# Forward transform of a spectral tower: column products issued per channel half, each after its own transpose

## The chip, the cores and the metric

One core of a Trainium2 chip runs the whole program. The metric is device microseconds (us) of one execution, as the median over several executions; lower is better. Beside TensorE (PE), VectorE (DVE), ScalarE (ACT), GpSimd (POOL) and the sync engine's DMA queue (SP), which issues every large transfer, work with their own instruction streams and meet only at semaphores.

## What is computed

The input is 128 images of 64 x 64 with 3 channels. They pass a four-layer spectral tower; its output goes on to a recurrent attention block and to a gated expert block, which are small here. One layer of the tower is, cut to what matters:

```python
def _spectral_conv(h, w1, w2):
    xf = jnp.fft.rfft2(h)
    top = jnp.einsum('bixy,ioxy->boxy', xf[:, :, :M1, :M2], w1)
    bot = jnp.einsum('bixy,ioxy->boxy', xf[:, :, -M1:, :M2], w2)
    ...
    return jnp.fft.irfft2(of, s=(h.shape[-2], h.shape[-1]))

for l in range(LAYERS):
    sc = _spectral_conv(h, w1r[l] + 1j * w1i[l], w2r[l] + 1j * w2i[l])
    pw = jnp.einsum('bihw,oi->bohw', h, pw_w[l]) + pw_b[l][None, :, None, None]
    y = sc + pw
    ...  # batch norm over images and pixels
    h = jax.nn.gelu(y, approximate=False)
```

Only 32 rows and 16 columns of frequencies are kept, so the transforms are done as matrix products with small tables of cosines and sines, in fp32.

## The kernel before, in words

Two images, 64 channels each, fill the 128 partitions; such a pair is the unit of work, and there are 64 pairs per layer. A layer has three stages: A, the forward transform (`a_phase` on every engine); B, the products with the spectral weights, mode by mode (`b_phase`, L737 on PE); C, the inverse transform with the pointwise product (`c_phase`, L761, L768, L785, L797), which also gathers the statistics of the norm. Layer 0 has a shorter stage A: since its input has 3 channels, it transforms only four packed pairs. So stage A runs 64 pairs in each of layers 1 to 3, and 4 pairs at the start: 196 in all.

Stage A for one pair, "a slot", is a pipeline over all engines:

1. SP loads the pair from DRAM (`arena<-field`, L493, 2048 KB) into one of two buffers `a_y`.
2. ACT applies norm and GELU in four quarters (L1257) into `a_x`.
3. DVE transposes each quarter in 32 x 32 blocks into `a_hT` (L1581, four of 128x1024), each raising `a_t1`.
4. PE makes the **row products** (L704): 64 matmuls of 256 columns per slot, 32x32 tiles of the array, a quarter `q` of 16 matmuls when `a_t1` has reached `q + 1`. They fill PSUM banks 0 to 3; banks 0 and 1 hold channel half 0, banks 2 and 3 channel half 1.
5. DVE transposes each channel half from PSUM into its half of `a_g` (L1595, two of 128x1024), each raising `a_t2`. Both wait for the end of the last quarter of the row products of their half.
6. PE makes the **column products** (L688): 16 matmuls of 512 columns, tiles of 64 rows by 32 columns of the array, into banks 4 and 5. Row half `b` of the array is the image, column group `j = 2 * part + ch` is the real or imaginary part and the channel half. The two rounds `r = 0, 1` accumulate, so each of the eight tiles gets two matmuls.
7. DVE transposes the result (L1588, two of 128x512) into `a_f2`, and SP stores it (`spectra<-arena`, L501, 512 KB).

Each fp32 matmul shows as two records in the trace. The order on the engines is written out by hand in `slot` (PE) and `a_slot` (DVE), with the steps of two pairs interleaved by `staggered` (L380 to L387). In slot `it`, DVE does: four L1581 of `it`, two L1588 of `it - 1`, two L1595 of `it`. PE does: column products of `it - 1`, then row products of `it`. PE waits for both L1595 of `it - 1` at once:

```python
if prev:
    pe.wait_ge(*a_t2.at(it - 1, 2))
    pe.sem_inc(pe_waits, 1)
    for r in range(2):
        for part in range(2):
            for ch in range(2):
                j = 2 * part + ch
                for b in range(2):
```

SP's load of pair `it + 2` waits for the GELU of `it` (L492 to L493) and is queued in order with the stores, each of which waits for its L1588.

Of the kernel before, what the change touches and what calls it, by code (L numbers as in the profile page):

```python
# [172 lines left out]
def build(nc, B, ins, consts, out, spectra, products, field, x_spectra):  # L173
# [7 lines left out]
    with ctx:  # L181
# [20 lines left out]
        cs = {k: cst[:, o:o + wd] for k, (o, wd) in offs.items()}  # L202
# [12 lines left out]
        a_y1, a_x0, a_g, a_f20, a_f21, a_hT, a_x1 = area(0, HW, HW, 2048, 1024, 1024, HW, HW)  # L215
# [51 lines left out]
        ps = ctx.enter_context(nc.psum_tensor("ps", [128, 8, BANK], F32))  # L267
# [3 lines left out]
        pe_waits = ctx.enter_context(nc.semaphore("pe_waits"))  # L271
# [13 lines left out]
        a_t1 = sem("a_t1", 4, 4, "vector")  # L285
        a_f1m = [sem(f"a_f1m{g}") for g in range(4)]
        a_t2 = sem("a_t2", 2, 2, "vector")
        a_f2m = [sem(f"a_f2m{b}") for b in range(2)]
# [53 lines left out]
        HALF = [slice(0, 64), slice(64, 128)]  # L342
# [329 lines left out]
        def _(pe):  # L672
# [3 lines left out]
            def a_phase(base, count, exchanged):  # L676
                def slot(p, buf, prev, cur):
                    it = base + p
                    if prev:
                        pe.wait_ge(*a_t2.at(it - 1, 2))  # L680
                        pe.sem_inc(pe_waits, 1)
                        for r in range(2):
                            for part in range(2):
                                for ch in range(2):
                                    j = 2 * part + ch
                                    for b in range(2):
                                        o = 64 * r + 32 * part
                                        mm = pe.matmul(ps[32 * j:32 * j + 32, 4 + b, :], cs["row_fwd"][HALF[b], o:o + 32],  # L688
                                                       a_g[HALF[b], 1024 * ch + 512 * r:1024 * ch + 512 * r + 512], start=(r == 0), stop=(r == 1))
                                        if r == 1 and j == 3:  # L690
                                            mm.then_inc(a_f2m[b].sem, 1)
                    if cur:
                        for q in range(4):
                            if q == 0:
                                pe.wait_ge(*a_t2.at(it - 1))
                            pe.wait_ge(*a_t1.at(it, q + 1))
                            pe.sem_inc(pe_waits, 1)
                            for wh in range(2):
                                for hh in range(2):
                                    for g in range(4):  # L700
                                        b, ch = (g // 2) ^ (hh * exchanged), g % 2
                                        j = 2 * b + hh
                                        o = 2048 * wh + 512 * q + 256 * hh
                                        mm = pe.matmul(ps[32 * j:32 * j + 32, 2 * ch + q // 2, 256 * (q % 2):256 * (q % 2) + 256],  # L704
                                                       cs["col_fwd"][32 * g:32 * g + 32, 32 * wh:32 * wh + 32],
                                                       a_hT[32 * g:32 * g + 32, o:o + 256], start=(wh == 0), stop=(wh == 1))
                                        if q == 3 and wh == 1 and hh == 1:
                                            mm.then_inc(a_f1m[g].sem, 1)
                staggered(pe, count, slot)

            a_phase(0, XT, 0)
# [2 lines left out]
            with pe.Fori(0, XN // 2) as j:  # L714
                for u in range(2):
                    it = 2 * j + u
# [145 lines left out]
            with pe.Fori(0, TURNS) as turn:  # L862
# [45 lines left out]
                for l in range(2):  # L908
# [3 lines left out]
                    for hp, col in image_blocks:  # L912
                        mm = pe.matmul(ps[hp, 4 * l + 0, col], t["mix_v"][hp, col], bd['W_v'][hp, hp], start=True, stop=True)
# [10 lines left out]
                for l in range(2):  # L924
                    t = tiles[l]
                    pe.wait_ge(*step("log_decay", turn, l))
                    for c in range(4):
                        mm = pe.transpose(ps[:, 4 * l + 3, 128 * c:128 * c + 128], t["log_decay"][:, 128 * c:128 * c + 128], cs["ident"])
                    mm.then_inc(*mark("w_turn", l))
                for l in range(2):  # L930
                    t = tiles[l]
                    pe.wait_ge(*step("wT", turn, l))
                    for c in range(4):
                        mm = pe.matmul(ps[:, 4 * l, 128 * c:128 * c + 128], t["log_decay_turned"][:, 128 * c:128 * c + 128], cs['cumulate'], start=True, stop=True)
# [5 lines left out]
                for l in range(2):  # L940
# [3 lines left out]
                    for hp, col in image_blocks:  # L944
                        mm = pe.matmul(ps[hp, 4 * l + 2, col], t["b_decayed"][hp, col], t["kk_decayed"][hp, col], start=True, stop=True)
                    mm.then_inc(*mark("p_nt", l))
                for l in range(2):
                    t = tiles[l]
                    for hp, col in image_blocks:
                        mm = pe.matmul(ps[hp, 4 * l + 3, col], t["kk_decayed"][hp, col], t["b_decayed"][hp, col], start=True, stop=True)  # L950
                    mm.then_inc(*mark("p_n", l))
                for l in range(2):
# [3 lines left out]
                    for hp, col in image_blocks:  # L956
                        mm = pe.matmul(ps[hp, 4 * l + 0, col], t["k_decayed"][hp, col], t["kk_decayed"][hp, col], start=True, stop=True)
                    mm.then_inc(*mark("p_mt", l))
                for l in range(2):
# [3 lines left out]
                    for hp, col in image_blocks:  # L963
                        mm = pe.matmul(ps[hp, 4 * l + 1, col], t["b_decayed"][hp, col], t["r_decayed"][hp, col], start=True, stop=True)
                    mm.then_inc(*mark("p_ab", l))
                for l in range(2):
# [3 lines left out]
                    for hp, col in image_blocks:  # L970
                        mm = pe.matmul(ps[hp, 4 * l + 2, col], t["k_decayed"][hp, col], t["r_decayed"][hp, col], start=True, stop=True)
                    mm.then_inc(*mark("p_ak", l))
                for l in range(2):
# [3 lines left out]
                    for hp, col in image_blocks:  # L977
                        mm = pe.matmul(ps[hp, 4 * l + 3, col], t["M_turned"][hp, col], t["v_turned"][hp, col], start=True, stop=True)
                    mm.then_inc(*mark("p_mv", l))
                for l in range(2):  # L980
# [3 lines left out]
                    for hp, col in image_blocks:  # L984
                        mm = pe.matmul(ps[hp, 4 * l + 0, col], t["N_join"][hp, col], t["X"][hp, col], start=True, stop=True)
                    mm.then_inc(*mark("q1_m", l))
                for l in range(2):
# [3 lines left out]
                    for hp, col in image_blocks:  # L991
                        mm = pe.matmul(ps[hp, 4 * l + 1, col], t["X_turned"][hp, col], t["Q"][hp, col], start=True, stop=True)
                    mm.then_inc(*mark("x1_m", l))
                for l in range(2):
                    t = tiles[l]
                    for hp, col in image_blocks:
                        mm = pe.matmul(ps[hp, 4 * l + 2, col], t["Q"][hp, col], t["X_turned"][hp, col], start=True, stop=True)
                    mm.then_inc(*mark("t1_m", l))
                for l in range(2):
# [3 lines left out]
                    for hp, col in image_blocks:  # L1003
                        mm = pe.matmul(ps[hp, 4 * l + 0, col], t["N_join"][hp, col], t["X"][hp, col], start=True, stop=True)
                    mm.then_inc(*mark("q2_m", l))
                for l in range(2):
# [3 lines left out]
                    for hp, col in image_blocks:  # L1010
                        mm = pe.matmul(ps[hp, 4 * l + 1, col], t["X_turned"][hp, col], t["Q"][hp, col], start=True, stop=True)
                    mm.then_inc(*mark("x2_m", l))
                for l in range(2):
                    t = tiles[l]
                    for hp, col in image_blocks:
                        mm = pe.matmul(ps[hp, 4 * l + 2, col], t["Q"][hp, col], t["X_turned"][hp, col], start=True, stop=True)
                    mm.then_inc(*mark("t2_m", l))
                for l in range(2):
# [3 lines left out]
                    for hp, col in image_blocks:  # L1022
                        mm = pe.matmul(ps[hp, 4 * l + 0, col], t["N_join"][hp, col], t["X"][hp, col], start=True, stop=True)
                    mm.then_inc(*mark("q3_m", l))
                for l in range(2):
# [3 lines left out]
                    for hp, col in image_blocks:  # L1029
                        mm = pe.matmul(ps[hp, 4 * l + 1, col], t["X_turned"][hp, col], t["Q"][hp, col], start=True, stop=True)  # L1030
                    mm.then_inc(*mark("x3_m", l))
                for l in range(2):
                    t = tiles[l]
                    for hp, col in image_blocks:
                        mm = pe.matmul(ps[hp, 4 * l + 2, col], t["Q"][hp, col], t["X_turned"][hp, col], start=True, stop=True)
                    mm.then_inc(*mark("t3_m", l))
                for l in range(2):
# [3 lines left out]
                    for hp, col in image_blocks:  # L1041
                        mm = pe.matmul(ps[hp, 4 * l + 0, col], t["N_join"][hp, col], t["X"][hp, col], start=True, stop=True)
                    mm.then_inc(*mark("q4_m", l))
                for l in range(2):
# [3 lines left out]
                    for hp, col in image_blocks:  # L1048
                        mm = pe.matmul(ps[hp, 4 * l + 1, col], t["X_turned"][hp, col], t["Q"][hp, col], start=True, stop=True)
# [99 lines left out]
                for l in range(2):  # L1149
                    t = tiles[l]  # L1150
                    for c in range(4):
                        o = (0 * 4 + c) * 128
# [20 lines left out]
                for l in range(2):  # L1173
                    t = tiles[l]
                    pe.wait_ge(*step("w0", turn, l))
                    for c in range(4):
                        o = (1 * 4 + c) * 128
# [957 lines left out]
```

## Time and profile before

| | us |
|---|---|
| median of 3 runs | 8247.71 (8246.43 to 8249.52) |
| the profiled execution's own time | 8246.58 |
| its span | 8244.6 |
| PE busy in the span | 6615.5 (80%) |
| DVE busy | 4840.9 (59%) |
| ACT busy | 4338.0 (53%) |

The line of a record is that of kernel.py; a group of records names what is written and read (`ps` is PSUM, `arena` the large buffer of SBUF). "Idle before" is the time in which the engine stood still just ahead of the group, with what ended it. PE busy counts overlapping matmuls once; PEclk is the clock granted to TensorE as a share of its full rate. Where two products of different tiles of the array are in flight together, their records overlap.

### The profile page before, as it was taken

Reading aid. Unit: us, or ns where it says so; the run is one execution under the profiler, and the core shown is the slowest. Engines: PE = TensorE matmul, PEld = TensorE weight load, DVE = VectorE, ACT = ScalarE, POOL = GpSimd, SP = SyncE. Lnnn points to the kernel's source line nnn. Section 1 sums busy time; section 2 is a strip of 40 time slices with the busy share of each in tenths; the row PEclk is TensorE's granted clock in tenths of the full one; section 3 lists DMA queues with packets and bytes.
Section 4 is the critical chain, followed back from the end, with each engine's and each line's share of the span. In section 5 each row is a group of like instructions: output and inputs, shape, how many; then the busy total and the mean of one; then the engine's idle time right before and its main releaser. Section 6 shows DMA issues by size and latency. Waiting matters only on the chain.

```text
span 8244.6 us, 327023 instructions
## 1 busy us (share of the span) xinstructions
PE 6615.5 (80%) x142381; PEld 4190.8 (51%) x142381; DVE 4840.9 (59%) x6940; ACT 4338.0 (53%) x4449; POOL 492.7 (6%) x271
## 2 busy tenths in 40 slices
PE   7789977769888867778888777688888899986666
PEld 3777753338666533367566433385665333324444
DVE  1137778871677778833777788616777222225555
ACT  4136654431577744412777544316776788863333
POOL 0320000004000000022000000140000000000000
PEclk8899988889999988889999888899999999998888
DMA  5967778779899978788999878798999333330000
GB/s 202 313 241 274 273 256 270 271 247 328 320 378 382 383 254 268 267 280 294 388 381 377 318 267 270 250 319 340 378 381 377 133 142 142 142 107 4 4 4 4
DMA packets 476221, 2109.15 MB, mean 256 GB/s; under 512 B 63776, under 2 KB 261280, under 8 KB 379040
## 3 DMA queue, kind: packets, MB, share of 16 engines
q1 hardware_dynamic: 476064, 2106.71, 70.3%
q8 instruction: 141, 2.31, 0.1%
q14 instruction: 16, 0.13, 0.0%
HBM read 1295.00 MB, written 809.50 MB: 255 GB/s over the span
## 4 chain that ended last, share of the span: by engine, by line
issue 66%; PE 18%; POOL 5%; DMA 4%; ACT 4%; DVE 2%; ACTq 0%; SPq 0%; POOLq 0%; DVEq 0%
PE ps L837 5%; DMA arena<-field 4%; POOL arena L664 3%; POOL arena L663 2%; PE ps L761 2%; PE ps L846 2%; ACT arena L1250 2%; ACT arena L1333 1%; PE ps L768 1%; DVE arena L1688 1%; PE ps L853 1%; PE ps L785 1%; ACT arena L1312 0%; PE ps L737 0%; PE ps L1100 0%
## 5 line engine op out<-in xcount | busy, mean ns | idle before, releaser
L1250 ACT ACTIVATE arena<-arena,norm 128x1024 f32<-128x1024 f32 x1024 | 1225.5, 1234 | 466.6 <-DMA arena<-field 465.3
L1257 ACT ACTIVATE arena<-arena,norm 128x1024 f32<-128x1024 f32 x784 | 908.8, 1230 | 948.1 <-DMA arena<-field 932.0
L1312 ACT ACTIVATE arena<-ps,small 128x1024 f32<-128x1024 f32 x1024 | 1082.1, 1107 | 570.8 <-PE ps L768 517.6
L1628 DVE BATCH_NORM_STATS2 stats_ax<-arena 128x512 f32 (+1 forms) x2048 | 1262.2, 679 | 196.5 <-ACT arena L1312 196.3
L737 PE MATMUL ps<-arena 128*128 128x128 f32 x4096 | 904.6, 389 | 179.3 <-DMA arena<-spectra 90.1
L768 PEld LDWEIGHTS ps<-cst,arena 32*64 32x64 f32 x65536 | 796.8, 133 | 447.9 <-issue 392.3
L688 PE MATMUL ps<-arena,cst 64*32 64x512 f32 x6272 | 589.3, 875 | 539.5 <-DVE arena L1595 539.5
L761 PE MATMUL ps<-arena,pw 64*64 64x512 f32 x6144 | 814.6, 634 | 255.0 <-ACT arena L1312 245.8
L737 PEld LDWEIGHTS ps<-arena 128*128 128x128 f32 x4096 | 898.0, 312 | 190.1 <-issue 189.9
L1581 DVE STREAM_TRANSPOSE arena<-arena 128x1024 f32<-128x1024 f32 x784 | 914.0, 1225 | 22.7 <-ACT arena L1257 22.7
L768 PE MATMUL ps<-cst,arena 32*64 32x64 f32 x65536 | 846.0, 235 | 44.5 <-issue 44.5
L704 PE MATMUL ps<-arena,cst 32*32 32x256 f32 x25088 | 803.3, 404 | 36.4 <-DVE arena L1581 18.2
L1612 DVE COPY arena<-ps 128x512 f32<-128x512 f32 x256 | 175.5, 691 | 1064.6 <-PE ps L737 861.3
L704 PEld LDWEIGHTS ps<-arena,cst 32*32 32x32 f32 x25088 | 478.8, 113 | 552.3 <-issue 411.9
L405 DVE COPY arena<-ps 128x512 f32<-128x512 f32 x768 | 477.7, 684 | 458.1 <-PE ps L785 457.9
L1638 DVE COPY arena<-ps 128x512 f32<-128x512 f32 x1024 | 633.5, 680 | 156.4 <-PE ps L797 156.4
L1296 ACT ACTIVATE arena<-ps 128x512 f32<-128x512 f32 x256 | 151.6, 597 | 999.2 <-PE ps L737 849.9
L1595 DVE STREAM_TRANSPOSE arena<-ps 128x1024 f32<-128x1024 f32 x392 | 466.9, 1230 | 320.6 <-PE ps L704 320.6
L1333 ACT ACTIVATE arena<-ps,fc1b 128x1024 f32<-128x1024 f32 x512 | 553.5, 1108 | 126.5 <-PE ps L837 126.5
L1672 DVE COPY arena<-ps 128x512 f32<-128x512 f32 x256 | 177.1, 692 | 728.4 <-PE ps L846 728.4
L785 PE MATMUL ps<-cst,arena 64*64 64x128 f32 x16384 | 517.6, 275 | 50.0 <-DMA arena<-products 46.3
L837 PE MATMUL ps<-arena,fc 64*128 64x512 f32 x2048 | 520.6, 624 | 32.0 <-ACT arena L1333 25.6
(321 smaller groups left out, 5856.2 us busy)
## 6 DMA issues: line engine op xcount, KB each, us to landing
arena<-field SPq DMA_DIRECT2D x448, 2048.0 KB, 9.0
field<-arena SPq DMA_DIRECT2D x256, 2048.0 KB, 12.5
arena<-spectra SPq DMA_DIRECT2D x32, 4096.0 KB, 16.7
products<-arena SPq DMA_DIRECT2D x128, 1024.0 KB, 6.2
arena<-products SPq DMA_DIRECT2D x256, 512.0 KB, 12.6
spectra<-arena SPq DMA_DIRECT2D x192, 512.0 KB, 3.9
spectra<-arena SPq DMA_DIRECT2D x16, 2048.0 KB, 7.1
arena<-in_wr SPq DMA_DIRECT2D x64, 512.0 KB, 7.2
```

The source lines that it names most:

```text
L704: mm = pe.matmul(ps[32 * j:32 * j + 32, 2 * ch + q // 2, 256 * (q % 2):256 * (q % 2) + 256], cs["col_fwd"][32 * g:32 * g + 32, 32 * wh:32 ...
L737: mm = pe.matmul(ps[0:B, 4 * (v % 2) + n, i * 128:i * 128 + 128], dv[:, v % 4, y], wv[:, y], start=True, stop=True)
L761: pe.matmul(ps[HALF[b ^ (r % 2 * now)], 4 + r, :], pw[HALF[of], 0, 64 * of:64 * of + 64], c_y[buf][HALF[of], n * BANK:(n + 1) * BANK], sta ...
L768: mm = pe.matmul(ps[HALF[b ^ (r % 2 * now)], 4 + r, k * 64:k * 64 + 64], c_gt[buf][32 * r:32 * r + 32, o + 64 * b:o + 64 * b + 64], cs["co ...
L837: pe.matmul(ps[:, 2 * (n % 3) + b, :], fc1[HALF[b], :], hv[HALF[b]], start=True, stop=True).then_inc(f_hid[b].sem, 1)
L1250: act.activation(v, v, func, bias=norm[:, 1:2], scale=norm[:, 0:1]).then_inc(s_h.sem, 1)
L1257: act.activation(a_x[buf][:, cols], a_y[buf][:, cols], func, bias=norm[:, 1:2], scale=norm[:, 0:1]).then_inc(a_h.sem, 1)
L1312: act.activation(c_o[1 - buf][:, o:o + 2 * BANK], ps[:, bank:bank + 2, :].rearrange("p a b -> p (a b)"), ACT.Identity, bias=layer_bias).th ...
L1333: act.activation(f_g[:, o:o + 2 * BANK], ps[:, bank:bank + 2, :].rearrange("p a b -> p (a b)"), ACT.Gelu, bias=fc1b[:, 0:1]).then_inc(f_ge ...
L1581: dve.transpose(dst, a_x[buf][:, 1024 * q:1024 * q + 1024]).then_inc(a_t1.sem, 1)
L1628: dve.bn_stats(stats[:, (p - 1) * 8 + n, :], c_o[1 - buf][:, n * BANK:(n + 1) * BANK]).then_inc(c_bn.sem, 1)
L1638: dve.tensor_copy(c_gt[buf][:, n * BANK:(n + 1) * BANK], ps[:, n, :]).then_inc(c_gte.sem, 1)
```

## The change

The body of the column products becomes a function `columns(ch)` that waits for the transpose of its own channel half (`a_t2` at 1 or at 2) and issues the eight matmuls of that half; it is called for half 0 and then for half 1. The row products become `rows(q)` and are otherwise as they were.

```diff
-                    if prev:
-                        pe.wait_ge(*a_t2.at(it - 1, 2))
+                    def columns(ch):
+                        pe.wait_ge(*a_t2.at(it - 1, ch + 1))
                         pe.sem_inc(pe_waits, 1)
                         for r in range(2):
                             for part in range(2):
-                                for ch in range(2):
-                                    j = 2 * part + ch
-                                    for b in range(2):
+                                j = 2 * part + ch
+                                for b in range(2):
...
+                    if prev:
+                        columns(0)
+                        columns(1)
                     if cur:
                         for q in range(4):
...
+                            rows(q)
```

On PE, from the first pass through the loop body of stage A, the column products (L688, L687 in the changed kernel) and the start of the row products (L704, L703) stand like this before; `a_t2` is raised by the transposes L1595, `a_t1` by L1581:

```order
L688 MATMUL ps<-arena,cst 32x512 [waits a_t2]
L688 MATMUL ps<-arena,cst 32x512 x15
L704 MATMUL ps<-arena,cst 32x256 [waits a_t2,a_t1]
L704 MATMUL ps<-arena,cst 32x256 x15
L704 MATMUL ps<-arena,cst 32x256 [waits a_t1]
```

and in the changed kernel like this:

```order
L687 MATMUL ps<-arena,cst 32x512 [waits a_t2]
L687 MATMUL ps<-arena,cst 32x512 x7
L687 MATMUL ps<-arena,cst 32x512 [waits a_t2]
L687 MATMUL ps<-arena,cst 32x512 x7
L703 MATMUL ps<-arena,cst 32x256 [waits a_t2,a_t1]
L703 MATMUL ps<-arena,cst 32x256 x15
```

What moved: one block of 16 matmuls behind one wait became two blocks of 8, each behind its own. No instruction is added to PE but the second wait and its count. DVE, which PE waits for, keeps its order; in the same loop body it reads, before and after alike but for line numbers:

```order
L1581 STREAM_TRANSPOSE arena<-arena 128x8x2x2x32 [waits a_h] x4
L1588 STREAM_TRANSPOSE arena<-ps 128x16x8x4 [waits x_st0,a_f2m0]
L1588 STREAM_TRANSPOSE arena<-ps 128x16x8x4 [waits a_f2m1]
L1595 STREAM_TRANSPOSE arena<-ps 128x16x2x2x16 [waits a_f1m2,a_f1m0]
L1595 STREAM_TRANSPOSE arena<-ps 128x16x2x2x16 [waits a_f1m3,a_f1m1]
```

Nothing moved there.

## Rows read from the trace of the kernel before

**Rows 1.** The page, part 2: PE clock in 40 slices of the span.
```profile
PEclk8899988889999988889999888899999999998888
```

**Rows 2.** Three stretches, stage A of layers 1 to 3: busy us by engine, PEclk, DMA share, GB/s.
```profile
core 0: us, PE busy (x) PEld busy (x) DVE busy (x) ACT busy (x) POOL busy (x), PEclk, DMA share, GB/s
1200.00:1820.00 620.00, 444.15 (x10144) 199.52 (x10128) 515.45 (x506) 290.37 (x251) 0.00 (x0) 0.85 0.78 263
2945.00:3560.00 615.00, 440.35 (x10080) 197.70 (x10072) 513.89 (x503) 290.71 (x251) 0.00 (x0) 0.85 0.78 264
4684.00:5300.00 616.00, 439.92 (x10080) 197.87 (x10080) 516.13 (x506) 287.67 (x248) 0.00 (x0) 0.85 0.78 262
```

**Rows 3.** Waits in 1230 to 1800 us (stage A of layer 1): total, times, longest.
```profile
ACT arena L1257 <- DMA arena<-field: 301.4, 59, 6.0
PE ps L688 <- DVE arena L1595: 159.7, 58, 2.8
DVE arena L1595 <- PE ps L704: 94.3, 59, 1.9
```

**Rows 4.** Groups of instructions, 1230 to 1800 us: busy, mean ns, idle before.
```profile
L1581 DVE STREAM_TRANSPOSE arena<-arena 128x1024 f32<-128x1024 f32 x232 | 270.5, 1224 | 0.0
L1595 DVE STREAM_TRANSPOSE arena<-ps 128x1024 f32<-128x1024 f32 x118 | 140.5, 1230 | 94.3 <-PE ps L704 94.3
L1588 DVE STREAM_TRANSPOSE arena<-ps 128x512 f32<-128x512 f32 x118 | 74.7, 670 | 0.0
```

**Rows 5.** Timeline: one usual slot and one short one, then the next slot's start.
```profile
1272.53 2.38 DVE L1595 STREAM_TRANSPOSE arena<-ps 128x1024 f32<-128x1024 f32 x2 [1.76 <-PE ps L704]
1275.06 2.58 PE L688 MATMUL ps<-arena,cst 64*32 64x512 f32 x32 [2.77 <-DVE arena L1595]
1277.56 4.68 PE L704 MATMUL ps<-arena,cst 32*32 32x256 f32 x128
...
1282.48 2.38 DVE L1595 STREAM_TRANSPOSE arena<-ps 128x1024 f32<-128x1024 f32 x2 [1.76 <-PE ps L704]
1284.79 4.82 DVE L1581 STREAM_TRANSPOSE arena<-arena 128x1024 f32<-128x1024 f32 x4
1285.01 1.95 PE L688 MATMUL ps<-arena,cst 64*32 64x512 f32 x32 [2.77 <-DVE arena L1595]
1286.89 3.96 PE L704 MATMUL ps<-arena,cst 32*32 32x256 f32 x128
1289.54 1.26 DVE L1588 STREAM_TRANSPOSE arena<-ps 128x512 f32<-128x512 f32 x2
1291.05 2.38 DVE L1595 STREAM_TRANSPOSE arena<-ps 128x1024 f32<-128x1024 f32 x2 [0.25 <-PE ps L704]
```

**Rows 6.** Timeline: the first and the last L1595 of layer 1's stage A.
```profile
1202.52 2.38 DVE L1595 STREAM_TRANSPOSE arena<-ps 128x1024 f32<-128x1024 f32 x2 [3.00 <-PE ps L704]
1818.52 2.38 DVE L1595 STREAM_TRANSPOSE arena<-ps 128x1024 f32<-128x1024 f32 x2 [1.78 <-PE ps L704]
```

**Rows 7.** Timeline: column and row products of a slot whose column products ran slowest.
```profile
1205.05 3.37 PE L688 MATMUL ps<-arena,cst 64*32 64x512 f32 x32 [2.75 <-DVE arena L1595]
1208.35 3.68 PE L704 MATMUL ps<-arena,cst 32*32 32x256 f32 x128
```

**Rows 8.** Stretches around the short slot: the two in it, and the one after.
```profile
1286.50:1289.90 3.40, 3.37 (x117) 1.86 (x112) 3.40 (x4) 0.00 (x0) 0.00 (x0) 1.00 0.91 386
1289.90:1293.30 3.40, 0.95 (x32) 0.40 (x22) 3.15 (x4) 2.36 (x3) 0.00 (x0) 1.00 0.39 111
1293.30:1296.70 3.40, 3.12 (x32) 0.76 (x32) 3.40 (x4) 2.28 (x3) 0.00 (x0) 0.50 1.09 303
```

**Rows 9.** Stage C of layer 1: a stretch, and the timeline inside it.
```profile
2505.00:2520.00 15.00, 12.79 (x423) 8.73 (x416) 11.55 (x20) 10.30 (x10) 0.00 (x0) 1.00 0.99 410
...
2513.45 2.09 PE L761 MATMUL ps<-arena,pw 64*64 64x512 f32 x16 [2.21 <-ACT arena L1312]
```

**Rows 10.** DMA in 1230 to 1800 us: issues, KB each, median us to landing.
```profile
arena<-field SPq DMA_DIRECT2D x58, 2048.0 KB, 8.8
spectra<-arena SPq DMA_DIRECT2D x59, 512.0 KB, 3.9
```

More of the change, by code:

```diff
@@ L683, in slot @@
                             for part in range(2):
-                                for ch in range(2):
-                                    j = 2 * part + ch
-                                    for b in range(2):
[L687 to L691, printed above, removed]
+                                j = 2 * part + ch
@@ new lines, in columns @@
+                                for b in range(2):
+                                    o = 64 * r + 32 * part
+                                    mm = pe.matmul(ps[32 * j:32 * j + 32, 4 + b, :], cs["row_fwd"][HALF[b], o:o + 32],
+                                                   a_g[HALF[b], 1024 * ch + 512 * r:1024 * ch + 512 * r + 512], start=(r == 0), stop=(r == 1))
+                                    if r == 1 and j == 3:
+                                        mm.then_inc(a_f2m[b].sem, 1)
@@ new lines, in rows @@
+                    def rows(q):
+                        if q == 0:
+                            pe.wait_ge(*a_t2.at(it - 1))
+                        pe.wait_ge(*a_t1.at(it, q + 1))
+                        pe.sem_inc(pe_waits, 1)
+                        for wh in range(2):
+                            for hh in range(2):
+                                for g in range(4):
+                                    b, ch = (g // 2) ^ (hh * exchanged), g % 2
+                                    j = 2 * b + hh
+                                    o = 2048 * wh + 512 * q + 256 * hh
+                                    mm = pe.matmul(ps[32 * j:32 * j + 32, 2 * ch + q // 2, 256 * (q % 2):256 * (q % 2) + 256],
+                                                   cs["col_fwd"][32 * g:32 * g + 32, 32 * wh:32 * wh + 32],
+                                                   a_hT[32 * g:32 * g + 32, o:o + 256], start=(wh == 0), stop=(wh == 1))
+                                    if q == 3 and wh == 1 and hh == 1:
+                                        mm.then_inc(a_f1m[g].sem, 1)
@@ L692, in slot @@
+                    if prev:
+                        columns(0)
+                        columns(1)
                     if cur:
                         for q in range(4):
[L694 to L708, printed above, removed]
```

## The prediction

> **What bounds the kernel now.** I read the page's clock line first, then one row per stretch of the three full stages A, then the waits in one of them, then its groups of instructions, and last the timeline slot by slot. In the clock line [rows 1] the reader is to see four dips to 8, the stages A: TensorE is granted less there than in stages C. The stretches [rows 2] say how much: 0.85 of full rate in each of the three stages, with DVE busy 83% and PE busy 72% of the time. The clock has two levels, 1.2 and 2.4 GHz, so 0.85 means that 30% of the time is spent at 1.2 GHz. The three stages take about 1850 us together, 22% of the span, and the change touches nothing else.
>
> The waits [rows 3] show that the largest wait, ACT for its load (301.4 us), holds up nobody: DVE's quarter transposes have no idle time before them at all [rows 4]. The two others form one loop. PE waits for DVE's pair of transposes L1595 (2.75 us per slot), and L1595 waits for PE's row products (94.3 us over 59 slots, 1.60 us each). DVE is never otherwise idle: its own work is 270.5 / 58 + 140.5 / 59 + 74.7 / 59, about 8.3 us per slot [rows 4]. So a slot lasts DVE's 8.3 us plus what PE is late.
>
> The timeline [rows 5] shows two kinds of slot, counted from one L1595 to the next. The usual one takes 1282.48 - 1272.53 = 9.95 us, with 1.76 us of DVE idle at its end. The short one takes 1291.05 - 1282.48 = 8.57 us, with 0.25 us. From the first to the last L1595 of a stage there are 63 slots in 1818.52 - 1202.52 = 616.0 us, 9.78 us in the mean [rows 6]: one slot in seven or eight is short. What differs between the kinds is not work but clock. In the short slot the column products take 1.88 us up to the row products (1285.01 to 1286.89); in the slowest they take 3.30 us (1205.05 to 1208.35) [rows 5, 7]. The short slot has 1.00 all through; its products end, PE is idle for 2.73 us while DVE runs the two L1595, and the next column products run at 0.50, which is 1.2 GHz [rows 8]. So PE's idle time between its row products and the next column products is paid twice: as time, and as half rate after it. In stage C, where the longest idle shown is 2.21 us, the clock stays at 1.00 [rows 9].
>
> **The change, part by part.**
>
> *The earlier start.* The two L1595 take 2.38 us together and 1.23 us each, so the first ends about 1.15 to 1.25 us after it starts, and PE needs 0.15 us more (1282.48 + 2.38 to 1285.01). Column products of half 0 now start about 1.38 us after the pair's start instead of 2.53 us. PE's idle time there falls from 2.75 to about 1.6 us.
>
> *Half the array.* This speaks against the change. Before, the eight matmuls of a round sit on eight different tiles (four column groups by two row halves). In each half of the change there are only four tiles, each with four records to run after each other. Does a set of four tiles cost as much as a set of eight? L761 has four tiles and 16 records and takes 2.09 us; L688 has eight tiles and 32 records and takes 1.95 us at full clock [rows 5, 9]. So it does: a set costs about 0.43 us whether it fills four tiles or eight (1.95 less a last latency of some 0.2, over four sets). Each half is then four sets, 1.72 us, the same as all of the column products before. Two bounds follow. If half 1, on its own column groups, runs beside half 0, it starts when its transpose is done, at 2.53 us, and ends as before: rows start 4.41 us into the slot. If the halves run one after the other, columns end at 1.38 + 8 x 0.43 = 4.82 us, and the row products start at about 4.98 us.
>
> The Trainium skill ("TensorE: Matmul & The Clock Gate", Part 3, "The mechanism") says that matmuls start and end strictly in program order. By it half 1 starts only behind half 0's last record, and the slot would be the 8.80 us of the next paragraph; no run here has shown it yet, and its "TensorEngine Tiling" page (Key properties) has different tiles execute in parallel, which would give the 8.57 us.
>
> *The row products.* They need a quarter transpose L1581 each. In the short slot the fourth ends at 1284.79 + 4.82 = 1289.61, 7.13 us into the slot, the row products end at 8.37 us (1286.89 + 3.96) and the next L1595 starts 0.20 us later. With columns beside each other this stays: 8.57 us. One after the other: 4.98 us plus the 3.62 us of row products without a pause (from 3.68 us in a slot where nothing held them [rows 7], the quarters being long there) plus 0.20 gives 8.80 us. DVE itself is done at 8.39 us (7.13 + 1.26 for L1588), so both are near DVE's own limit.
>
> *The clock.* If PE's idle time of 1.6 us no longer brings the half rate, every slot is of the short kind. I take this as likely: the idle left is below the 2.21 us that stage C bears at 1.00 and well below the 2.73 us that is followed by 0.50 [rows 8, 9]. This is the real gain of the change; the earlier start by itself gives next to nothing at full clock, as the column products take twice the sets.
>
> *What is added.* One wait and one count on PE per slot. From DVE's end to PE's start there are 0.15 us; exposed in all 192 slots that would be 29 us, and it can't be below nothing. I take 0, since half 0's sets still run when half 1's wait is passed. PE now reads one half of `a_g` while DVE writes the other. No row has the two together; L1581 beside full-rate column products takes 4.82 us for four against 4.66 us in the mean, so I put up to 0.1 us on L1595, and nothing as the other end.
>
> *The sum.* Between 8.57 and 8.80 us, with a little of the 0.1 us, I take 8.72 us: nearer to the second, since half 0's eight matmuls stand ahead of half 1's in one queue. The gain is 9.78 - 8.72 = 1.06 us in 3 x 63 slots, 200 us, and 1.2 us in each of the three slots between the four pairs at the program's start, 4 us. The profiled execution at 8246.6 us becomes 8042.6; the median of the runs stands 1.1 us above it, so about 8044, said as **8045 us**. Next in line behind PE is DVE itself: 8.3 us of work per slot leaves 0.4 us to win.
>
> **What stays hidden.** Loads: DMA share 0.78 at 9.78 us per slot is 7.6 us of full share [rows 2], under 8.72 us; ACT's four GELU quarters wait 5 us per slot for loads and have nobody waiting. The store and the next load leave after L1588, earlier by what the slot shrinks.
>
> **The rivals.**
>
> *A, slower: the clock still falls and the halves run one after the other.* The mechanism: with four tiles in use the array looks half idle, so the half rate comes as often as now, while the column products have twice the sets to run at it. Price: the 8.80 us slot, with 30% of it (rather 3.1 us) at half rate, loses half of that, 1.55 us, to 10.35 us: 0.57 us more than 9.78, times 189, 108 us, so about 8355 us. Were all sets at half rate, the slot would be 1.38 + 6.88 + 0.16 + 3.62 + 0.20 = 12.24 us and the time 8710 us. It decides from a slot above 9.78 us, that is from 1 us of half-rate loss on. Against it: the idle time that the loss follows shrinks by over a third. Chance 0.12.
>
> *B, no change: the clock still falls, and the halves do overlap.* Then half 1 ends as all columns did, and slots stay at 9.95 us with few short ones: 8245 us, give or take 15. The same comes out if half 0 doesn't start before the second transpose's end but overlaps fully, so that the change doesn't do what it says. Against it: the row of order has a wait of its own for each block. Chance 0.07.
>
> *C, faster but less: the loads become the bound.* At 8.72 us the DMA share would be 0.87. A load lands in 8.8 us [rows 10], and ACT needs 4.7 us after it before its buffer is free: 13.5 us for two slots, against 17.4 available. It would need loads of 12.5 us to bind. If DMA holds a slot at 9.1 us, the gain is 0.68 x 189, 128 us: 8118 us. Chance 0.08.
>
> **How the numbers follow.** Forecast 0.70, A 0.12, B 0.07, C 0.08, and 0.03 for a surprise on the fast side (slots at DVE's 8.4 us: 8245 - 1.38 x 192, 7980). The forecast's own range is 8.57 to 8.95 us per slot, 8015 to 8090. The range for 8 in 10 takes in C and slots that lose the clock now and then: 8005 to 8140. It leaves out A and B. A measurement of this kernel tells 0.2%, some 16 us, from no change. Faster by more: 0.70 + 0.08 + 0.03 = 0.81; within: 0.06; slower: 0.13, A and the upper edge of B.
>
> **What would show it.** Right: PEclk in the stages A at 0.97 or more; PE's wait for L1595 about 1.6 us per slot; idle before L1595 at 0.2 to 0.5 us; 63 slots in about 549 us. The halves' question is read from the time between the first column product and the first row product: 3.0 us if they overlap, 3.6 us if not. Wrong: PEclk at 0.85 or lower with slots near 10 us or above (A, B), or idle before L1581 with ACT or DMA behind it (C).

## The result, and the profile after

| | before | changed |
|---|---|---|
| median, us | 8247.07 (8238.0 to 8249.52, 4 runs) | 7997.03 (7990.47 to 8005.82, 4 runs) |
| ratio | | 0.9699, 95% interval 0.9683 to 0.9716 |
| profiled execution, its own time | 8246.58 | 7990.47 |
| its span | 8244.6 | 7988.5 |

The change makes the kernel 250 us faster, 3.0%. I had forecast 8045 us with a range from 8005 to 8140, so the sign was right, the gain of 202 us was too small, and the time fell 8 us below the range.

The clock line of the page (part 2) answers to [rows 1]. The runs of 8 that marked the stages A are gone. Single slices still show 8, two of them where the second and the third stage A begin, and the 8 at both ends stays.

```profile
PEclk8899999999999989989999899989998999988888
```

Stretches over the stages A of layers 1 to 3 in the changed kernel, which answer to [rows 2] (busy us by engine, PEclk, DMA share, GB/s; the first runs some 20 us past its stage's end):

```profile
1200.00:1760.00 560.00, 434.15 (x10183) 213.00 (x10162) 515.07 (x508) 291.39 (x251) 7.44 (x4) 0.98 0.90 302
2870.00:3400.00 530.00, 427.55 (x10019) 208.97 (x10000) 507.79 (x501) 286.83 (x247) 0.00 (x0) 0.99 0.89 302
4530.00:5060.00 530.00, 424.42 (x9952) 208.06 (x9952) 507.19 (x500) 284.32 (x245) 0.00 (x0) 1.00 0.89 301
```

PE's granted clock went from 0.85 to 0.98, 0.99 and 1.00, and DVE's busy share from 83% to 96% (507.79 of 530 in the second). DMA share rose from 0.78 to 0.89, while the same transfers pass in less time.

The groups of instructions of the changed kernel in 1230 to 1760 us, for [rows 4] (busy, mean ns, idle before):

```profile
L1587 DVE STREAM_TRANSPOSE arena<-arena 128x1024 f32<-128x1024 f32 x240 | 277.4, 1228 | 0.0
L687 PE MATMUL ps<-arena,cst 64*32 64x512 f32 x1952 | 186.2, 593 | 97.4 <-DVE arena L1601 97.4
L1601 DVE STREAM_TRANSPOSE arena<-ps 128x1024 f32<-128x1024 f32 x122 | 145.4, 1230 | 16.7 <-PE ps L703 16.7
L1594 DVE STREAM_TRANSPOSE arena<-ps 128x512 f32<-128x512 f32 x122 | 78.6, 692 | 2.2 <-PE ps L687 2.2
```

DVE's idle time before L1601 is 16.7 / 61, 0.27 us per slot, where it was 1.60 us. The mean record of the column products is 593 ns; it was 871 ns in the same stage before. PE still waits 97.4 / 61, 1.60 us per slot, for the first of the two transposes.

Two consecutive slots of the changed kernel, for [rows 5], and the first and last L1601 of the stage, for [rows 6] (start, length, engine, line, count, idle before):

```profile
1201.97 2.39 DVE L1601 STREAM_TRANSPOSE arena<-ps 128x1024 f32<-128x1024 f32 x2 [2.13 <-PE ps L703]
...
1256.34 2.38 DVE L1601 STREAM_TRANSPOSE arena<-ps 128x1024 f32<-128x1024 f32 x2 [0.25 <-PE ps L703]
1257.71 0.18 PEld L687 LDWEIGHTS ps<-arena,cst 64*32 64x32 f32 x8 [2.05 <-issue]
1257.74 3.05 PE L687 MATMUL ps<-arena,cst 64*32 64x512 f32 x32 [1.60 <-DVE arena L1601]
1258.17 0.15 PEld L687 LDWEIGHTS ps<-arena,cst 64*32 64x32 f32 x4 [0.28 <-issue]
1258.60 0.42 PEld L687 LDWEIGHTS ps<-arena,cst 64*32 64x32 f32 x12 [0.28 <-issue]
1258.65 4.59 DVE L1587 STREAM_TRANSPOSE arena<-arena 128x1024 f32<-128x1024 f32 x4
...
1260.72 3.76 PE L703 MATMUL ps<-arena,cst 32*32 32x256 f32 x128
1263.17 1.27 DVE L1594 STREAM_TRANSPOSE arena<-ps 128x512 f32<-128x512 f32 x2
...
1264.68 2.38 DVE L1601 STREAM_TRANSPOSE arena<-ps 128x1024 f32<-128x1024 f32 x2 [0.25 <-PE ps L703]
...
1733.44 2.38 DVE L1601 STREAM_TRANSPOSE arena<-ps 128x1024 f32<-128x1024 f32 x2 [0.25 <-PE ps L703]
```

Three readings. A slot takes 1264.68 - 1256.34 = 8.34 us, shorter than even the short slot before (8.57). The stage's 63 slots take 1733.44 - 1201.97 = 531.5 us, 8.44 us in the mean, 84.5 us less than 616.0. The other two stages go from 615.2 to 531.8 us and from 614.0 to 530.4 us. That makes 251.5 us together, nearly all of the 256 us by which the span fell. And the column products take 2.98 us up to the row products (1257.74 to 1260.72). Eight sets of 0.43 us (a set is one record on each of the tiles that a block uses) one after the other would need 3.44 us. The weight loads show why they don't: four come for half 0 at 1258.17, but twelve within 0.42 us from 1258.60, four for half 0 and already eight for half 1, released by the second transpose that ends 2.38 us into the slot. So half 1 starts beside the last of half 0 and ends as if it were alone.

The clock still falls now and then. Of the 189 slots 184 take less than 9 us, where it was 26 before; each stage has one or two longer ones near its start. In this one PE stands still for 2.15 us amid the row products, for nothing that the profile shows, and the column products after it take 4.40 us up to the row products (1222.97 to 1227.37), at a PEclk of 0.50:

```profile
1220.25 1.44 PE L703 MATMUL ps<-arena,cst 32*32 32x256 f32 x17 [2.15 <-issue]
1222.97 4.47 PE L687 MATMUL ps<-arena,cst 64*32 64x512 f32 x32 [1.28 <-DVE arena L1601]
...
1221.00:1224.00 3.00, 1.72 (x17) 0.43 (x12) 2.43 (x3) 2.37 (x3) 0.00 (x0) 0.50 1.15 297
```

### The profile page after: what moved, and what is told of

Read it like the earlier page. It is cut to its first block, busy times and chain, and to the rows that moved or that the text cites. A ratio compares the mean times of both kernels' runs of the same rounds, so it can differ in the third digit from the quotient of the medians.

```text
span 7988.5 us, 327405 instructions
## 1 busy us (share of the span) xinstructions
PE 6577.1 (82%) x142381; PEld 4228.3 (53%) x142381; DVE 4832.7 (60%) x6940; ACT 4343.7 (54%) x4449; POOL 492.7 (6%) x271
## 3 DMA queue, kind: packets, MB, share of 16 engines
q8 instruction: 142, 2.33, 0.1%
## 4 chain that ended last, share of the span: by engine, by line
issue 65%; PE 19%; POOL 5%; DMA 5%; ACT 4%; DVE 2%; ACTq 0%; SPq 0%; POOLq 0%; DVEq 0%
PE ps L843 5%; DMA arena<-field 4%; POOL arena L664 3%; POOL arena L663 2%; PE ps L767 2%; PE ps L852 2%; ACT arena L1256 2%; PE ps L774 1%; ACT arena L1339 1%; DVE arena L1694 1%; PE ps L859 1%; PE ps L791 1%; ACT arena L1318 0%; PE ps L743 0%; PE ps L880 0%
## 5 line engine op out<-in xcount | busy, mean ns | idle before, releaser
L687 PE MATMUL ps<-arena,cst 64*32 64x512 f32 x6272 | 603.6, 601 | 312.2 <-DVE arena L1601 312.2
L703 PE MATMUL ps<-arena,cst 32*32 32x256 f32 x25088 | 754.6, 380 | 44.5 <-issue 26.2
L703 PEld LDWEIGHTS ps<-arena,cst 32*32 32x32 f32 x25088 | 466.2, 105 | 400.7 <-issue 280.2
L663 POOL TENSOR_TENSOR arena<-zero,arena 64x1024 f32<-64x1024 f32 x128 | 241.9, 1890 | 4751.2 <-DMA arena<-in_wi 4751.2
## 6 DMA issues: line engine op xcount, KB each, us to landing
arena<-spectra SPq DMA_DIRECT2D x32, 4096.0 KB, 16.7
```

## The experiments

Each kernel was compared with the kernel before, run on the same chip. That took 8241.67 us for the kernels with 512 and 128 filler columns and for the two in which both halves wait for both transposes, and 8246.23 us for the other four. "Filler" is one more matmul per slot, put behind the row products, on constants:

```diff
                     if cur:
                         for q in range(4):
...
+                    if cur:
+                        pe.matmul(ps[:, 6, 0:512], cs["ident"], cst[:, 0:512], start=True, stop=True)
```

It needs no data of the slot and writes to a PSUM bank that stage A doesn't use. It gives PE something to do where it idles, and starts nothing earlier.

### Was it the clock, or the earlier start?

The kernel before with this filler of 512 columns:

> The kernel before, and after the row products of each slot of stage A one more matmul of 128 x 128 weights on 512 constant columns into PSUM bank 6, which nobody reads there (about 0.9 us at full clock; it adds work and changes no result). Theory C (the clock): what the change gained is that PE's idle time between row products and column products fell from 2.75 to 1.60 us and no longer brings the half rate. Then this kernel, which starts no column product earlier but has PE idle for only about 1.8 us, gets PEclk 0.97 or more in the stages A, slots of 8.57 to 8.70 us in place of 9.78, and 8030 to 8060 us in all. Theory S (the earlier start by itself): the gain came from half 0 starting 1.13 us earlier. Then this kernel stays at 8240 to 8260 us, or is slower by the added work.

Measured: 8040.98 us (8034.1 to 8042.92), ratio 0.9749, interval 0.9732 to 0.9765. 201 us of the change's 250 us come with no edit to the column products at all. A stretch and one slot of this kernel:

```profile
1230.00:1760.00 530.00, 418.86 (x9778) 190.52 (x9762) 509.75 (x485) 273.34 (x236) 0.00 (x0) 1.00 0.89 291
...
1308.78 2.38 DVE L1597 STREAM_TRANSPOSE arena<-ps 128x1024 f32<-128x1024 f32 x2 [0.25 <-PE ps L704]
1311.09 4.96 DVE L1583 STREAM_TRANSPOSE arena<-arena 128x1024 f32<-128x1024 f32 x4
1311.31 1.95 PE L688 MATMUL ps<-arena,cst 64*32 64x512 f32 x32 [1.67 <-DVE arena L1597]
1313.19 4.09 PE L704 MATMUL ps<-arena,cst 32*32 32x256 f32 x128
...
1317.48 1.25 DVE L1597 STREAM_TRANSPOSE arena<-ps 128x1024 f32<-128x1024 f32 x1 [0.26 <-PE ps L704]
```

The clock is 1.00, PE idles 1.67 us, and the column products still start 2.53 us into the slot (1308.78 to 1311.31). The slot is 8.70 us. Its three stages A take 195 us less than before, where the change takes 251.5 us off them. Theory S, the earlier start by itself, falls.

### How much idle time?

> As the kernel with 512 constant columns, with 128 (about 0.3 us), so that PE is idle for about 2.4 us. If the clock hangs on how long PE idles, this lies between the kernel before (2.75 us) and that with 512 columns (1.8 us): theory C expects part of the short slots, 8100 to 8220 us; theory S expects 8245 us, no change.

Measured: 8242.93 us, ratio 1.0, interval 0.9988 to 1.0012, where 8100 to 8220 was expected. Theory C's interpolation was a miss.

> The kernel before with an added matmul of 256 constant columns in each slot. With 128 columns PE idled for 2.33 us per slot and nothing changed; with 512 columns it idled for 1.67 us and the clock stayed up. Here it idles for about 2.1 us. Theory C expects a value between 8041 and 8243 us; if the step is sharp, it is one of the two within 20 us.

Measured: 8188.31 us, ratio 0.9931, interval 0.9909 to 0.9954: between the two, nearer to the lesser dose, and neither of them within 20 us. The waits of PE for DVE's transposes in 1230 to 1760 us, first with 128 columns, then with 256 (total, times, longest):

```profile
PE ps L688 <- DVE arena L1597: 128.3, 55, 2.4
```

```profile
PE ps L688 <- DVE arena L1597: 116.7, 55, 2.1
```

| filler columns | PE idle per slot, us | PEclk | slots under 9 us, of 189 | median, us |
|---|---|---|---|---|
| none (1230 to 1800) | 2.75 | 0.85 | 26 | 8241.67 |
| 128 | 2.33 | 0.85 | 29 | 8242.93 |
| 256 | 2.12 | 0.87 | 72 | 8188.31 |
| 512 | 1.67 | 1.00 | 186 | 8040.98 |

PE idle and PEclk are those of layer 1's stage A; the slots are those of all three stages. The clock does not follow the idle time in proportion. Shortening it from 2.75 to 2.33 us bought nothing; at 2.12 us the gain is 58 us against that run's own kernel before (8246.23 us), and at 1.67 us it is 201 us. In each of these kernels nearly all slots are of one of two kinds, short (under 9 us) or long (most near 9.95 us), and the filler changes how many are short. The idle time alone does not say how many: with 256 columns PE idles for 2.12 us per slot in layer 1 and in layer 2 (116.7 / 55 and 124.8 / 59), but 17 of 63 slots are short in the one and 35 in the other. PEclk in layer 2 is 0.92:

```profile
2960.00:3520.00 560.00, 428.83 (x9866) 200.31 (x9850) 503.91 (x486) 273.73 (x236) 0.00 (x0) 0.92 0.82 275
```

The change, at 1.60 us, lies on the good side. A filler shortens the idle time and adds matmul work at once, so these runs don't tell the two apart. The next kernel does: its slot has the same matmuls as that of the change.

### The order of issue without the earlier start

```diff
                     def columns(ch):
-                        pe.wait_ge(*a_t2.at(it - 1, ch + 1))
+                        pe.wait_ge(*a_t2.at(it - 1, 2))
```

> The changed kernel, but both halves wait for both transposes, so that only the order of issue of the change is left, and no earlier start. PE idles 2.75 us as before. Theory C: the clock falls as before (PEclk 0.85) and the column products take more sets of four tiles: if half 1 can start when half 0 has two of its four sets behind it, six sets instead of four, at partly half rate 1 to 1.5 us more per slot, slots near 10.3 to 11 us, 8350 to 8480 us. Theory S: slots lose just the earlier start, and are 9.5 to 9.95 us (8200 to 8250 us).

Measured: 8290.82 us (8274.73 to 8297.71), ratio 1.0047, interval 1.0029 to 1.0065. Slower than before, so theory S's 8200 to 8250 us fails, but by less than theory C's 8350 to 8480 us, which fails too. The only difference to the changed kernel is one number in one wait, and it is worth 294 us. One slot and a stretch of this kernel:

```profile
1312.37 2.38 DVE L1601 STREAM_TRANSPOSE arena<-ps 128x1024 f32<-128x1024 f32 x2 [2.01 <-PE ps L703]
1314.90 2.93 PE L687 MATMUL ps<-arena,cst 64*32 64x512 f32 x32 [2.76 <-DVE arena L1601]
1317.76 4.47 PE L703 MATMUL ps<-arena,cst 32*32 32x256 f32 x128
1322.46 2.38 DVE L1601 STREAM_TRANSPOSE arena<-ps 128x1024 f32<-128x1024 f32 x2 [2.01 <-PE ps L703]
...
1230.00:1760.00 530.00, 383.10 (x8536) 192.81 (x8520) 429.27 (x426) 248.35 (x215) 0.00 (x0) 0.84 0.80 263
```

PE idles 2.76 us, the clock is 0.84 and the slot 10.09 us, against 9.95 before; in the mean over the stage it is 9.95 against 9.78 us. So with the matmuls of the change but PE's old idle time, the clock is down again. And the sets of four do not cost the 1 to 1.5 us per slot that the expectation gave them.

With the filler of 512 columns on top:

> The same with the added matmul of 512 constant columns: order of issue of the change, no earlier start, clock held up. It measures how far the halves overlap when both may start at once: from the first column product to the first row product 1.9 us if all eight tiles run together (slots 8.6 us), 2.7 us if half 1 starts after two of half 0's four sets (slots near 9.0 to 9.2 us, total near 8110 to 8140 us), 3.6 us if they run one after the other (slots 9.8 us, total 8250 us).

Measured: 8002.26 us (7995.98 to 8008.54), ratio 0.9704, interval 0.9683 to 0.9724: as fast as the change itself, with no column product started earlier (2.53 us into the slot, 1308.77 to 1311.30). One slot:

```profile
1308.77 2.38 DVE L1603 STREAM_TRANSPOSE arena<-ps 128x1024 f32<-128x1024 f32 x2 [0.33 <-PE ps L703]
1311.08 4.67 DVE L1589 STREAM_TRANSPOSE arena<-arena 128x1024 f32<-128x1024 f32 x4
1311.30 2.09 PE L687 MATMUL ps<-arena,cst 64*32 64x512 f32 x32 [1.69 <-DVE arena L1603]
1313.32 3.68 PE L703 MATMUL ps<-arena,cst 32*32 32x256 f32 x128
...
1317.22 1.25 DVE L1603 STREAM_TRANSPOSE arena<-ps 128x1024 f32<-128x1024 f32 x1 [0.28 <-PE ps L703]
```

The 32 records of the two blocks take 2.09 us, against 1.95 in one block: not 3.6 us, and not the 2.7 us of a partial overlap. Each tile has four records of 0.43 us, and eight sets of four tiles would need 3.44 us. So the blocks run together. The column products' records by short stretches show it directly (the count behind PE's busy time is that of the records in flight), first in this kernel, then in the changed one, where half 0 starts alone:

```profile
1311.25:1311.40 0.15, 0.10 (x4) 0.13 (x8) 1.00 0.99 239
1311.40:1311.60 0.20, 0.20 (x8) 0.20 (x15) 1.00 1.32 307
```

```profile
1257.70:1257.85 0.15, 0.11 (x4) 0.14 (x8) 1.00 0.92 280
1257.85:1258.05 0.20, 0.20 (x4) 0.04 (x5) 1.00 0.94 279
```

Half 0 alone has four records in flight. With both halves free to start, a second four join 0.17 us behind the first, long before half 0's next set is due at 0.43 us. The Trainium skill ("TensorE: Matmul & The Clock Gate", Part 3, "The mechanism") has matmuls start strictly in program order; here the trace disagrees, since half 1's first records start ahead of half 0's second to fourth sets. The Trainium skill's page "TensorEngine Tiling" (Key Properties) says that tiles execute independently; the 2.09 us agree.

### Is anything left of PE's clock in the changed kernel?

> The changed kernel with the added matmul of 512 constant columns in each slot (0.9 us, while PE is idle for 1.60 us). Theory C (the clock): PE's clock is at full rate already, and DVE sets the slot, so that nothing is gained and nothing lost: 7985 to 8010 us, slots of 8.35 us. A rival, that PE's clock in the changed kernel still costs something, expects 5 to 20 us less; another, that PE's time counts, expects up to 0.9 us more per slot (8170 us).

Measured: 7980.18 us (7980.06 to 7980.29, 2 runs), ratio 0.9677, interval 0.9649 to 0.9705. That is 17 us under the change's 7997.03, below theory C's 7985 to 8010 us, and by its size it would fit the first rival's 5 to 20 us. The interval overlaps the change's own (0.9683 to 0.9716), and the traces decide against that rival: the three stages A, where the filler stands, take 530.7, 531.3 and 530.5 us here and 531.5, 531.8 and 530.4 us in the change, 1.2 us apart in all. So the filler gains about nothing there, and what lies behind the rest of the 17 us is not shown. PE idles only 33.0 / 61, 0.54 us per slot, and DVE's part is nearly the same as without the filler:

```profile
L1603 DVE STREAM_TRANSPOSE arena<-ps 128x1024 f32<-128x1024 f32 x122 | 145.4, 1230 | 15.4 <-PE ps L703 15.4
```

### Why is the slot 8.34 us and not 8.57?

Compare the kernel before with 512 filler columns (one block) and the kernel with both waits late and the same filler (two blocks). Both have PE idle 1.7 us and the clock at 1.00 and 0.99, and the row products are not what differs first: DVE's four quarter transposes take 4.96 us in the one and 4.67 in the other. With the one block they also ran long in the short slot before (4.82 us [rows 5]).

```diff
                         for r in range(2):
-                            for part in range(2):
-                                for ch in range(2):
+                            for ch in range(2):
+                                for part in range(2):
```

> The kernel before with the added matmul of 512 constant columns, and in the column products the channel half outside the part (tiles in the order 0, 2, 1, 3 instead of 0, 1, 2, 3), both rounds as before, one wait. It asks why DVE's four quarter transposes take 4.94 us per slot with the old order at full clock and 4.6 us with the halves in blocks. If the order of the column groups matters, they take 4.6 us here too, and slots are near 8.45 us (8005 us). If what matters is that the sets of eight run in step (the blocks put the two halves 0.17 us apart), they stay at 4.94 us and the slots at 8.69 us (8041 us).

Measured: 8030.32 us (8020.57 to 8040.07, 2 runs), ratio 0.9737. The interval, 0.97 to 0.9774, holds both expectations, so the trace has to decide. The group of quarter transposes in 1230 to 1760 us, first of the kernel in the old order, then in this one, then in two blocks, each with filler:

```profile
L1583 DVE STREAM_TRANSPOSE arena<-arena 128x1024 f32<-128x1024 f32 x240 | 296.0, 1303 | 0.0
```

```profile
L1583 DVE STREAM_TRANSPOSE arena<-arena 128x1024 f32<-128x1024 f32 x240 | 290.4, 1277 | 0.0
```

```profile
L1589 DVE STREAM_TRANSPOSE arena<-arena 128x1024 f32<-128x1024 f32 x240 | 277.9, 1232 | 0.0
```

Over 60 slots that is 4.93, 4.84 and 4.63 us. The order of the column groups gives back 0.09 us, a third of what the two blocks give. In the kernel before, whose column products mostly ran at the lower clock (871 ns a record in the mean), it was 4.66 us (270.5 / 58). So the way in which full-rate column products are issued stretches DVE's transposes beside them, and the blocks end that. Whether it is the step of 0.17 us between the two blocks, or something else in their order, stays open.

### What sets the slot now?

```diff
-                            dst = a_f2[1 - buf].rearrange("p (k b y x) -> p b y k x", b=2, y=M2, x=4)[:, b]
-                            dve.transpose(dst, ps[:, 4 + b, :].rearrange("p (a y e) -> p y a e", a=16, e=2)).then_inc(a_f2e.sem, 1)
+                            ys = M2 if stored is x_st else M2 // 2
+                            dst = a_f2[1 - buf].rearrange("p (k b y x) -> p b y k x", b=2, y=M2, x=4)[:, b, 0:ys]
+                            dve.transpose(dst, ps[:, 4 + b, :].rearrange("p (a y e) -> p y a e", a=16, e=2)[:, 0:ys]).then_inc(a_f2e.sem, 1)
```

> The changed kernel with DVE's transposes L1594 of the results shortened to half of their columns in layers 1 to 3, so half of the spectra handed to stage B there are stale: it leaves out work. If DVE sets the slot alone, it shrinks by what is left out, near 0.6 us, to 7.75 us (7875 us). If PE's chain of column and row products stands close behind, the slot stops at what that needs: row products end at 2.38 + 2.00 + 3.4 + 0.4 and 0.2 us for the start of L1601, 8.2 us or a little less (7965 us).

This kernel leaves out half of each transpose of the result. Measured: 7994.74 us (7987.45 to 8002.03), ratio 0.9694, interval 0.9662 to 0.9726. No gain, so both times expected were missed. One slot of this kernel and the next one's start:

```profile
1304.46 2.38 DVE L1602 STREAM_TRANSPOSE arena<-ps 128x1024 f32<-128x1024 f32 x2 [0.78 <-PE ps L703]
1306.77 4.63 DVE L1587 STREAM_TRANSPOSE arena<-arena 128x1024 f32<-128x1024 f32 x4
1308.85 3.79 PE L703 MATMUL ps<-arena,cst 32*32 32x256 f32 x128
1311.30 0.76 DVE L1595 STREAM_TRANSPOSE arena<-ps 128x256 f32<-128x256 f32 x2
1312.84 1.25 DVE L1602 STREAM_TRANSPOSE arena<-ps 128x1024 f32<-128x1024 f32 x1 [0.78 <-PE ps L703]
```

The 0.5 us that L1595 gives up (0.76 in place of 1.27 us) turn into idle time, 0.78 in place of 0.25 us, and the slot stays at 8.38 us. What bounds it is a chain through both engines: the pair of transposes, the four quarter transposes up to 1311.40, the last quarter of the row products, which ends 1.24 us after that (1308.85 + 3.79), and 0.20 us to the next pair. The transposes of the result, 1.27 us, fit into the shadow of that last quarter. In the changed kernel DVE is idle for 0.25 of the 8.34 us, so its own work would allow about 8.1 us. PE's own chain stands close behind, as the second expectation had it: its row products take 3.79 us here, and 3.68 us in the slot at 1313.32 above, so the last quarter is held up by only some 0.1 us. That expectation's terms add up to 8.38 us, the slot as measured; the 8.2 us that it gives was a slip of addition.

## Why the prediction was right or wrong

**The loop and its price: right.** Nearly all of the gain is in the stages A of layers 1 to 3, 84.5, 83.4 and 83.6 us, and the loop between L1595 and the row products was what set the slot. The 4 us forecast for the program's first four pairs didn't come: their three slots took 29.8 us before and take 30.9 us now, since the third is 14.17 us long. One reading was off without a bearing on the sum: the column products of [rows 7], 3.30 us, are not the slowest. Those that start at 1214.77 us take 3.56 us.

**The clock as the real gain: right, and shown.** The filler alone, at 1.67 us of idle time, gives 8040.98 us; that this is close to the 8045 I had forecast for the change is chance. The earlier start (8290.82 to 7997.03 us) works through PE's clock: with the filler in its place the kernel without it is at 8002.26 us. My reason for expecting the clock to hold was weaker than the result: I leaned on a 2.21 us gap in stage C that the clock had borne, but in stage A 2.33 us bought nothing and 2.12 us only 58 us. Had the change shortened the idle time by 0.5 us and not by 1.15 us, that argument would have misled me.

**Half the array: the first term that failed.** The prediction put the slot "Between 8.57 and 8.80 us" and took 8.72, "nearer to the second, since half 0's eight matmuls stand ahead of half 1's in one queue". The runs showed full overlap: column products of 2.98 us, where I had said 3.0 us for overlap and 3.6 us for none. So the upper end doesn't occur, and leaning to it, with a little for PE reading `a_g`, made the slot 0.15 us too long (8.72 less 8.57), 28 us over 189 slots. The slower rival A stood on the same end. Without the earlier start, and with the clock down, the blocks cost 49 us, where A gave 108 us even with the earlier start. Its thought that four tiles in use make the array look half idle has no sign in the trace either: PEclk is 1.00 from 1257.70 to 1260.70 us, through a half 0 that starts alone.

**The row products: the larger term, and the one that took the time below the range.** The lower end, 8.57 us, took over the short slot's 7.13 us for the end of the fourth quarter transpose. Its four transposes took 4.82 us, and they were themselves stretched by column products in one block at full clock. In two blocks they take 4.59 us, the fourth ends at 6.90 us, and the slot is 8.34 us: 0.23 us less in both, 43 us over 189 slots. The prediction had 4.82 and the mean of 4.66 us side by side, and used them only to price L1595. I took the best slot in the trace for a bound, when the change alters what made it as long as it was. Even with the overlap taken as full, that bound gives 8015 us, still 18 us above the measured time. The few long slots near the start of each stage go the other way: they raise the mean from 8.34 to 8.44 us, 19 us. Together that is 28 + 43 - 19, 52 us, which is the miss (8042.6 forecast for the profiled execution, 7990.47 measured). The branch that came closest is the surprise, slots at 8.4 us and 7980 us, to which the prediction gave 0.03 and no mechanism.

**PE reading `a_g` beside DVE's second transpose: nothing.** L1601 takes 2.38 us per pair as before.

**The rivals.** B and C didn't come: DMA share went to 0.89 and 0.90, over my 0.87, and in the full stages A nobody on the chain waited for a load. "Next in line is DVE itself" was half right: the chain through the last quarter stands just ahead of it.

## What to carry to other kernels

Where TensorE idles in every turn of a loop and its granted clock is below 1, price the idle time twice, and test with a filler matmul on constants before any reordering: here one added matmul per slot gave four fifths of what the change gave. A shorter wait that leaves the clock where it is may be worth little: here the gain was not in proportion to the idle time taken away. Don't take the fastest turn in a trace as the bound for a changed loop unless what lengthens that turn is known and stays.

## What was not expected of the hardware

- Two blocks of matmuls on disjoint column groups run together even where the whole of one stands ahead of the other in program order: 32 records in 2.09 us, against 1.95 us when the eight tiles alternate.
- DVE's 128x1024 transposes beside column products at full clock took 1303 ns in the mean with all eight tiles in one block, 1277 ns with the column groups in another order, and 1232 ns in two blocks. The data that they move is the same in all three.
- PE's idle time per slot against its clock: 2.33 us at 0.85, 2.12 us at 0.87 in one layer and 0.92 in the next, 1.67 us at 1.00.
